# Message pass of a graph network: the edge part copied into the row buffer by ScalarE, the table rows added by an accumulating gather

## What was changed

A row buffer is filled in the other order. ScalarE first copies the edge part, 289 columns, from PSUM into the row buffer; then the gather adds the table row to what lies there. The gather waits for that copy in place of the scaling of four groups ago, and ScalarE's copy takes over the wait for the scaling. VectorE's four joins per group are gone, and its variance products wait for the gathers themselves. The weight tile gets one more column, so that the copy also sets the last variance column; the columns behind it are set to zero once. TensorE's edge product waits for the copy of the chunk before.

```diff
+EW = TV + 1
@@ message_pass, GpSimd
+            nc.gpsimd.memset(rows[:, :, :, EW:TR], 0.0).then_inc(ones_set, 1)
             nc.gpsimd.memset(hid[:, :, :, H:HC], 1.0).then_inc(ones_set, 1)
+            pool.wait_ge(ones_set, 2)
...
                     if t in (0, TG // 2):
-                        wait_for(pool, scaled, s * NC_CH - NC_CH * RING + (t // CHUNK + NC_CH // 2))
+                        pool.wait_ge(evicted, s * NC_CH + (t // CHUNK + NC_CH // 2))
                         carry(pool, m["went"][0])
                     nc.gpsimd.indirect_dma_start(
                         rows[:, k, t, :], None, m["table"],
-                        bass.IndirectOffsetOnAxis(idx[:, k * TG + t:k * TG + t + 1], axis=0)).then_inc(gathered[k][t], 16)
+                        bass.IndirectOffsetOnAxis(idx[:, k * TG + t:k * TG + t + 1], axis=0),
+                        compute_op=ALU.add).then_inc(gathered[k][t], 16)
@@ TensorE, edge_part
-                    wait_for(pe, joined, s * NC_CH + (c - 1))
+                    wait_for(pe, evicted, s * NC_CH + (c - 1))
...
-                        last = nc.tensor.matmul(ps_e[:, c % 2, j, 0:TV], ea_t[:, k, t // QK, :], m["wm"][:, t % QK, :],
+                        last = nc.tensor.matmul(ps_e[:, c % 2, j, 0:EW], ea_t[:, k, t // QK, :], m["wm"][:, t % QK, :],
@@ VectorE
-            def join(s, i, k, c):
-                for t in range(c * CHUNK, (c + 1) * CHUNK):
-                    dve.wait_ge(gathered[k][t], i * 16 + 16)
-                dve.wait_ge(ea_done, s * NC_CH + (c + 1))
-                r = rows[:, k, c * CHUNK:(c + 1) * CHUNK, 0:TV]
-                nc.vector.tensor_tensor(r, r, ps_e[:, c % 2, :, 0:TV], ALU.add).then_inc(joined, 1)
...
             def var_products(s, i, k):
                 dve.wait_ge(edges_in[k], i * 48 + 48)
-                dve.wait_ge(joined, s * NC_CH + NC_CH)
+                for t in range(TG):
+                    dve.wait_ge(gathered[k][t], i * 16 + 16)
...
@@ ScalarE
+            def evict(s, k):
+                if from_step(s, RING):
+                    act.wait_ge(scaled, (s - (RING - 1)) * NC_CH)
+                for c in range(NC_CH):
+                    act.wait_ge(ea_done, s * NC_CH + (c + 1))
+                    nc.scalar.activation(rows[:, k, c * CHUNK:(c + 1) * CHUNK, 0:EW], ps_e[:, c % 2, :, 0:EW],
+                                         ACT.Copy).then_inc(evicted, 1)
...
-            act.wait_ge(ones_set, 1)
+            act.wait_ge(ones_set, 2)
+            evict(0, 0)
 
             def step(s, i, k):
                 pair = i * 2 + k // 2 - 1
+                if not isinstance(s, int) or s + 1 < sh.G:
+                    evict(s + 1, (k + 1) % RING)
                 if k % 2 and (not isinstance(s, int) or s >= 2):
                     multiply(s - 2, (k - 2) % RING, pair)
```

More of the change, by code:

```diff
@@ L91, in ring_steps, with ring_steps_to_end, from_step @@
             step(i * RING + k, i, k)
+def ring_steps_to_end(engine, n, step):
+    for k in range(RING):
+        step(k, 0, k)
+    with engine.Fori(1, n // RING - 1) as i:
+        for k in range(RING):
+            step(i * RING + k, i, k)
+    for k in range(RING):
+        step(n - RING + k, n // RING - 1, k)
+def from_step(s, first):
+    return not isinstance(s, int) or s >= first
 def pair_steps(engine, n, step):
@@ L472, in message_pass @@
         gathered = m["gathered"]
-        (ea_done, joined, stat, var_ok, newton, multiplied, scaled, activated, placed, summed,
+        (ea_done, evicted, stat, var_ok, newton, multiplied, scaled, activated, placed, summed,
          ones_set) = own = semaphores(
-            nc, m, "msg", ["ea_done", "joined", "stat", "var_ok", "newton", "multiplied", "scaled", "activated",
+            nc, m, "msg", ["ea_done", "evicted", "stat", "var_ok", "newton", "multiplied", "scaled", "activated",
                            "placed", "summed", "ones_set"])
@@ L642, in even_step @@
                 pair = i * 2 + k // 2 - 1
-                join(s, i, k, 0)
                 root_shift(pair)
-                join(s, i, k, 1)
                 root_guess(pair)
@@ L651, in even_step @@
                 root_times(pair, 0)
-                join(s, i, k, 2)
                 root_step(pair, 0)
-                join(s, i, k, 3)
                 root_square(pair, 1)
@@ L692, in step @@
                 if isinstance(s, int) and s < 2:
-                    for c in range(NC_CH):
-                        join(s, i, k, c)
                     var_products(s, i, k)
@@ L738, in gelu @@
                     nc.scalar.activation(h, h, ACT.Gelu).then_inc(activated, 1)
-            act.wait_ge(ones_set, 1)
+            act.wait_ge(ones_set, 2)
+            evict(0, 0)
             def step(s, i, k):
                 pair = i * 2 + k // 2 - 1
+                if not isinstance(s, int) or s + 1 < sh.G:
+                    evict(s + 1, (k + 1) % RING)
                 if k % 2 and (not isinstance(s, int) or s >= 2):
                     multiply(s - 2, (k - 2) % RING, pair)
-                if not isinstance(s, int):
+                if from_step(s, RING):
                     store(act, s - 4)
@@ L753, in step @@
                     gelu(s - 2, (k - 2) % RING)
-            ring_steps(act, sh.G, step)
+            ring_steps_to_end(act, sh.G, step)
             store(act, sh.G - 4)
@@ L1788, in build @@
             for n, shape, dt in (
-                    ("w1c", [P, H], F32), ("wtab", [P, TV], F32), ("btab", [P, TV], F32), ("wm", [P, QK, TV], F32),
+                    ("w1c", [P, H], F32), ("wtab", [P, TV], F32), ("btab", [P, TV], F32), ("wm", [P, QK, EW], F32),
                     ("b1b", [P, H], F32), ("g1b", [P, H], F32), ("be1b", [P, H], F32),
```

## The program it belongs to

```python
h = concat(x[src], edge_attr) @ W1 + b1          # 412500 x 256
h = layernorm(h) * g1 + be1
h = gelu(h, tanh form)
msg = segment_sum(h, dst, num_nodes)             # 12500 x 256, W2 is applied per node later
```

## Where the time went without the edit

| | before |
|---|---|
| median of 3 runs | 10017.82 us (10006.69 to 10031.22) |
| the profiled execution's own time | 10057.12 us |
| its span | 10055.4 us |
| PE busy | 8267.2 us, 82% |
| VectorE busy | 5707.0 us, 57% |
| ScalarE busy | 3036.8 us, 30% |
| GpSimd busy | 5722.9 us, 57% |
| granted TensorE clock, mean | 0.942 |

### Its profile

One profiled execution on the slowest core, in us unless ns is written; L12 is line 12 of the kernel. 1 busy time (PEld: TensorE's weight loads), 2 busy tenths in 40 slices (PEclk: granted clock), 3 DMA queues, 4 the chain that ended last, 5 costly groups with the idle time before them and its releaser, 6 DMA issues. The chain is left out here.

```text
span 10055.4 us, 175479 instructions
## 1 busy us (share of the span) xinstructions
PE 8267.2 (82%) x42333; PEld 4414.8 (44%) x42333; DVE 5707.0 (57%) x16858; ACT 3036.8 (30%) x4832; POOL 5722.9 (57%) x5564
## 2 busy tenths in 40 slices
PE   5887788887887788886888885899999759999982
PEld 3444444444444444443444444444444334444441
DVE  5777777777777777776999997311111131111114
ACT  2333333333333333332999994100000020000001
POOL 1777777777777777774000000566666437666660
PEclk9999999999999999998999997999999879999995
DMA  6555555555555555554555554777877658777783
GB/s 197 155 156 154 153 153 154 154 154 156 154 153 154 153 154 156 154 154 114 225 222 229 220 228 157 255 250 249 257 249 251 158 184 258 251 249 252 249 220 107
DMA packets 1010089, 1922.26 MB, mean 191 GB/s; under 512 B 242343, under 2 KB 843680, under 8 KB 996513
## 3 DMA queue, kind: packets, MB, share of 16 engines
q1 hardware_dynamic: 620614, 1075.64, 31.1%
q0 software_dynamic: 266496, 757.95, 28.3%
q10 hardware_dynamic: 122560, 83.43, 3.0%
HBM read 1535.57 MB, written 380.84 MB: 191 GB/s over the span
## 5 line engine op out<-in xcount | busy, mean ns | idle before, releaser
L507 POOL DMA_INDIRECT msg_rows<-table,msg_idx x3232 | 3497.7, 1082 | 988.4 <-issue 858.1
L980 POOL DMA_INDIRECT conv_rows<-conv_table,conv_idx x2304 | 2205.7, 957 | 2812.2 <-DMA conv_idx<-in_src 1752.6
L1015 PE MATMUL conv_ps_dense<-conv_adj,split 128*128 128x484 bf16 x14112 | 3026.7, 373 | 150.7 <-DMA conv_adj<-counts 82.2
L523 PE MATMUL msg_ps_e<-wm,msg_ea_t 128*128 128x288 f32 x6464 | 2054.0, 454 | 901.0 <-DVE msg_rows L562 883.7
L1015 PEld LDWEIGHTS conv_ps_dense<-conv_adj,split 128*128 128x128 bf16 x14112 | 1351.8, 97 | 1698.8 <-issue 150.8
L523 PEld LDWEIGHTS msg_ps_e<-wm,msg_ea_t 128*128 128x128 f32 x6464 | 1186.5, 201 | 1708.7 <-DVE msg_rows L562 1316.7
L562 DVE TENSOR_TENSOR msg_rows<-msg_rows,msg_ps_e 128x576 f32<-128x576 f32 x1616 | 1210.1, 749 | 1099.3 <-DMA msg_rows<-table,msg_idx 993.1
L535 PE MATMUL msg_ps_sum<-msg_hid,msg_onehot 128*64 128x257 f32 x6464 | 1652.1, 400 | 12.8 <-ACT msg_hid L738 12.8
L1038 DVE TENSOR_TENSOR cols<-cols,conv_ps_dense 128x11 f32 x2112 | 352.7, 167 | 1928.2 <-DVE cols L1038 1295.5
L881 PE MATMUL count_ps<-count_marks,count_rows 128*128 128x363 bf16 x6336 | 1143.6, 320 | 204.7 <-ACT count_held L892 152.2
L729 ACT ACTIVATE msg_hid<-msg_rows,msg_rstd 128x256 f32<-128x256 f32 x1616 | 686.0, 496 | 1875.9 <-DVE msg_rstd L610 1865.2
(11 more groups left out here) (210 smaller groups left out, 3273.5 us busy)
## 6 DMA issues: line engine op xcount, KB each, us to landing
conv_adj<-counts SPq DMA_DIRECT2D x1344, 423.5 KB
counts<-count_held SPq DMA_DIRECT2D x96, 2964.5 KB, 8.6
msg_ea_t<-in_ea_t SPq DMA_DIRECT2D x404, 128.0 KB
msg_ea_n<-in_ea_n SPq DMA_DIRECT2D x404, 128.0 KB
msg_rows<-table,msg_idx POOLq DMA_INDIRECT x3232, 3.3
conv_rows<-conv_table,conv_idx POOLq DMA_INDIRECT x2304
msg_window<-acc ACTq DMA_DIRECT2D x404, 64.2 KB
acc<-msg_window ACTq DMA_DIRECT2D x404, 64.2 KB
```

What stands on the lines that cost most here:

```text
L507: nc.gpsimd.indirect_dma_start(rows[:, k, t, :], None, m["table"], bass.IndirectOffsetOnAxis(idx[:, k * TG + t:k * TG + t + 1], axis=0)).t ...
L523: last = nc.tensor.matmul(ps_e[:, c % 2, j, 0:TV], ea_t[:, k, t // QK, :], m["wm"][:, t % QK, :], start=True, stop=True)
L980: nc.gpsimd.indirect_dma_start(rows[:, r, t, :], None, m["conv_table"][layer], bass.IndirectOffsetOnAxis(idx[:, r * TG + t:r * TG + t + 1] ...
L1015: last = nc.tensor.matmul(ps_dense[k][:, 0:dense], m["split"][:, c * CH_B + b, q * D:(q + 1) * D], adj[:, n % A_RING, :, :, b * SW:(b + 1) ...
```

## Timing with the edit

Slower: a run takes 24.0% more time than it did.

| | before | after |
|---|---|---|
| median of 3 runs | 10017.82 us | 12424.91 us (12418.1 to 12428.44) |
| ratio of the times | | 1.2399, 95% interval 1.2375 to 1.2423 |
| span of the profiled execution | 10055.4 us | 12423.1 us |
| VectorE busy | 5707.0 us | 4741.7 us |
| ScalarE busy | 3036.8 us | 4083.8 us |

What follows compares the result with a forecast made beforehand. GpSimd's issuing of gathers was taken to bound the message pass. 10,018 us before, plus 400 us of stalls and 50 us for the adding gather, gave about 10,470 us, with a range of 10,000 to 11,400 us.

Steps and rivals of the forecast that it cites:

- GpSimd's issue bounds the stage before: Message pass: 3,232 gathers busy 3,497.7 us and idle 988.4 us before them fill the whole stage, 4,486 us.
- taking the joins away buys nearly nothing: VectorE's joins, 4 x 0.75 us per group, are off the limiting path; removing them frees 1,210 us of VectorE only.
- the adding gather would cost about 50 us: Gathers' DMA queue: reading the destination may raise its share from 45.0% to 90%, landings come later; some 50 us, unpriced.
- the new dependence stalls GpSimd by 2.0 us in every second group: Gather after copy: allowed 13.1 us after the last issue, against 11.1 us of issuing; 202 x 2.0 = about 400 us.
- The other end: Message pass: TensorE and ScalarE no longer trail VectorE, GpSimd stays the limit at 1.39 us per gather; within 0.3%: 0.18.
- The upper part of the range: Gathers' DMA queue: times up to 11,400 us, kept for the adding gather's reads of its destination and later landings.

## Looking back

### Why the prediction had the direction and missed the size

**The outcome and its cause.** The kernel became 2,407 us slower, 12424.91 against 10017.82 us, because two features of the change each stretch a group of eight gathers from 11.1 us to more than 15. First, a gather that adds keeps GpSimd busy for 1,545 ns (median) where one that overwrites takes 947, so that eight with their gaps take 15.2 us (2,310 gathers in 4,400 us). With the adding gather alone, in the order of before, the kernel took 11719.91 us. Second, the new order ties ScalarE and TensorE into a loop that is longer than GpSimd's work. With the new order alone, and a gather that overwrites, it took 12015.47 us at 16.0 us per group. Both together give 17.1 us per group: the loop's wait between the store and the load of the window (the sums of 64 nodes, which ScalarE's queue writes to HBM and reads back) grew from 3.3 to 4.2 us (means of six turns) with the adding gathers beside it on the DMA engines, which is most of the step from 16.0; that the gathers' load is its cause was not tested by itself. Each of the two features alone makes some 70% or more of the loss (1,682 and 1,977 us against the same chip's 10038.34 us), so undoing only one of them gives back little. With the gather plain and the loop shortened (two of the four copies moved behind the multiply and the window's store and load) it took 10647.41 us.

**That GpSimd's issue bounds the stage before: right. That taking the joins away buys nearly nothing: not tested by itself.** A gather that GpSimd issues for longer made the kernel longer by just that, 1,686 us of busy time and 1,682 us of time. Without its 1,210 us of joins VectorE waits 2,052.2 us for landings before its variance products, but no run takes only the joins away. With them gone and the overwriting gather kept, GpSimd's gathers were busy for 3,234.0 us in place of 3,497.7, and its longer waits hid that; with adding gathers it was 5,203.1 us without joins and 5,183.9 with them.

**That the adding gather would cost about 50 us: wrong, and this step failed first.** The prediction looked for the price on the DMA engines, and there it came close: it weighed twice the time per row, and 19.1 us of engine time per gather in place of 10.0 were measured, with room left at 55.9%. But the engines were not the limit; GpSimd was, at 1.39 us a gather, and the prediction itself said so. It carried that rate over to an instruction of another kind that no row had shown. The term measures 3,232 x about 0.52 us = 1,686 us. With rows of half the length the instruction still took 1,545 ns and the kernel 11658.41 us (one run), so the price does not go by bytes; what it goes by stays open, as every gather had 128 rows. The packets of a gather rose from 48 to 144, at both lengths. The Trainium skill says in "DMA: Bandwidth & Descriptors", section "SWDGE vs HWDGE vs iDMA", that accumulation during a DMA belongs to the path on which GpSimd computes the descriptors in software; the trace agrees in that the adding gather is an instruction of GpSimd, whose 1,545 ns don't follow the bytes. The overwriting gather is one too, with 947 ns, and what GpSimd does in the added time no trace here shows.

**That the new dependence stalls GpSimd by 2.0 us in every second group, 400 us in all: that the copies hold the gathers back was right, the chain and the size were not.** The prediction followed one pass from a gather's landing through VectorE, GELU, TensorE and the copy to the next gather. The chain that binds has no gather in it: in 5,000 us of the stage ScalarE waited for VectorE, through which the gathers reach it, for 49 us (0.8 us for the reciprocal root, 48.4 us for scaled rows), and its GELUs stood 816.9 us behind the window's store and load. ScalarE does all four copies, then the multiply and the window's store, then the load, which waits for the store to land, and only then the GELU on which TensorE waits; between the issue of store and load alone lie 4.2 us (mean of six turns). The prediction had the copies and the GELU in this queue, but not the store and the load. TensorE idles meanwhile, and its next eight matmuls take 3.69 us at a granted clock of 0.50 in place of 1.95 us at 1.00. With the plain gather the order costs about 16.0 - 11.1 = 4.9 us in every group, 1,977 us in all, not 2.0 in every second one. Moving two copies behind the round trip brought 1,368 us back with the plain gather and 550 us with the adding one, where GpSimd's issue of 15.6 us per group then became the limit. How much of the loop is round trip and how much is the slow clock was not taken apart by a run; by the rows of one turn it is 3.6 us between store and load and some 2.3 us for the clock, the second an estimate. A chain of the kind that was predicted appears only in the kernel with the plain gather and the shortened loop: there ScalarE waits 678.5 us in 3,800 us for the root behind a landing, once in two groups, and the next gather waits for copies that stand behind it. That kernel is still 605 us above the one before; how much of it is this chain is not shown.

The Trainium skill describes TensorE's two clock levels in "TensorE: Matmul & The Clock Gate", section "What's actually happening": half clock is the state of an idle array, and work lifts it. The trace agrees, with 1.00 before the pause of 6.8 us and 0.50 behind it.

**The other end, that the chain has slack and the time stays at 10,010 us, did not come.** The upper part of the range, up to 11,400 us, was kept for the DMA engines' load, and left out both a longer instruction and a closed loop.

### What to carry to other kernels

When a stage is bound by the rate at which one engine issues, price a change to that very instruction first: a busy time per instruction holds only for the form that the trace has shown, and a saving on any other engine can't repay it. When work moves to an engine with an in-order queue, write down that engine's whole turn, with the waits for DMA round trips in it, and follow it until it closes on itself; a wait that cost nothing while the queue was idle stands ahead of everything put behind it. Two limits of like length hide each other: test them in all combinations, since undoing one shows only a part of its cost.

### What the runs showed of the hardware

- An indirect gather of 128 rows that adds to its destination in SBUF was 1,545 ns on GpSimd against 947 ns for one that overwrites, at 1,280 bytes a row, and the same 1,545 ns at 640 bytes. It was 144 packets at either length, against 48.
- At 1,280 bytes a row the adding gather took 4.2 us from issue to landing, against 3.3 us for the overwriting one before (2.9 us in the new order), and 19.1 us of DMA engine time against 10.0; at 640 bytes it took 3.4 us and 11.2 us.
- Eight summing matmuls took 3.69 us at a granted clock of 0.50, behind 6.8 idle us, and 1.95 us at 1.00. TensorE's mean granted clock in the steady part of the stage was 0.95 before (600 to 4400 us) and 0.80 after (600 to 5600 us), for the same work; a summing matmul's mean was 399 ns and then 513 ns.
- ScalarE copied 128 x 578 values from PSUM in 656 ns, where VectorE's join of 576 took 749 ns.
